# Attention with a mixture of experts: sparse tiles counted over seven rows of tokens instead of over pairs of rows

## The chip, the cores and the metric

One Trainium2 chip, one core. The time is that of one execution on the device, in microseconds (us). PE is the matrix engine (TensorE), with PEld for its weight loads, DVE the vector engine, ACT the scalar engine, POOL GpSimd, SP the engine that issues most DMAs. L12 is line 12 of the kernel file before the change.

## The reference, cut to what matters

The input has 8 rows of 512 tokens with 128 numbers each.

```python
x = x + attention(layernorm(x))      # 16 heads of 8; sin(30 * logits / sqrt(8)) in place of softmax
h = layernorm(x)
probs = sigmoid(h @ Wr.T + rb)       # 8 routed experts
scores, idx = top_k(probs, 2)        # each token takes two of them
cw = (one_hot(idx, 8) * scores[..., None]).sum(-2)
out = expert_shared(h)
for e in range(8):
    out = out + cw[..., e:e + 1] * expert_e(h)
x = x + out                          # expert(h) = (silu(h Wg) * (h Wu)) Wd, hidden width 256
```

## The kernel before, in words

**Slots.** Every engine walks the same list of slots a = 0, 1, 2, ..., and what it does in a slot is fixed when the program is built. A row of tokens has 32 slots (SLOTS); slots 0 to 255 are the attention of the rows 0 to 7, and row b + 1 starts at slot 32 (b + 1). In an even slot PE makes the scores of two slots (L635) and adds up values of an earlier pair (L648); in every slot ACT takes the sine (L885). What a row needs for the next one (normalization, projections, the stores and loads by which queries and keys are laid out anew) and for the mixture of the row before (residual, second normalization, the router's top two, ranking of the tokens) stands at slots within the row, written out by hand (S_STOREQ = 7, S_LOADQ = 12, S_STOREK = 14, S_LOADK = 20, S_XT2 = 16, S_PREFIX = 23, S_SCATTER = 27, ...). From slot 256 (TAIL) on there is only the mixture.

**Tiles.** The work of the experts is cut into tiles of 128 tokens. A tile has twelve matmuls of gate_up (L757 to L759: four pieces of three), then silu on ACT (L906), hid on DVE (L1190), its fp16 upper half (DVE L1197 or ACT L911) and lower half (POOL L1395 or DVE L1201), and six slots later six matmuls of down (L775 to L777). There are three kinds. Shared tiles: the shared expert, four per row; DVE adds the result to the row (L1220). Full tiles: row 7 (DENSE) goes through all eight experts without sorting, 32 tiles. Sparse tiles: rows 0 to 6, sorted by expert, so that a tile belongs to one expert.

**Sparse tiles.** The rows are taken in the groups (0, 1), (2, 3), (4, 5), (6,). For a group PE ranks the tokens per expert (ranks), DVE works out every token's two places (parts, places) and the expert of every tile (tile_experts). POOL scatters the tokens to these places in memory (scatter, L1403, one indirect DMA per 128 tokens and choice, from x_pack to x_sorted, which SP had cleared). SP loads them with DMA transposes, two tiles at a time (load_rows, L518). PE reads the experts of six tiles at a time into registers (look_up). Since every expert's part is rounded up to whole tiles, a group of two rows has 16 + 7 = 23 tiles, and the single row 8 + 7 = 15: 84. The result is copied (DVE L1211 or ACT L918) and stored by SP (store_y, L533). When all tiles of a group are stored, POOL gathers them back in the order of the tokens (gather, L1414), and DVE adds the two shares of each token to its row (combine, L1233: four operations per row and choice), after which SP stores the row.

**The planner.** plan() hands out slots in order: before TAIL each odd slot takes a sparse tile if one is due, else a shared one; from TAIL on every slot takes one. 76 tiles stand before TAIL (49 sparse, 27 shared), 72 after it (35 sparse, 5 shared, 32 full). gather_slots() and combine_slot() place the way back: row 0 is combined at slot 198, row 1 at 210, then at 275, 287, 306, 318 and 328; the last down stands at slot 333. In the tail ACT makes the upper half of hid (HI_ACT), POOL or DVE the lower (LO_DVE: the slots in which POOL gathers, and those near the end).

Of the kernel before, what the change touches and what calls it, by code (L numbers as in the profile page):

```python
# [15 lines left out]
P = 128  # L16
# [58 lines left out]
S_PREFIX, S_DISPATCH, S_SCATTER = 23, 24, 27  # L75

# [40 lines left out]
def plan():  # L117
# [54 lines left out]
def batches():  # L172
# [30 lines left out]
def gather_slots():  # L203

    taken = {scatter_slot(g, k) for g in range(len(ROUTE_GROUPS)) for k in range(SCATTERS[g])}
    out = []
    for g in range(len(ROUTE_GROUPS)):

        a, mine = Y_SLOT[LAST_RANK[g]] + 6, []
        while len(mine) < SCATTERS[g]:  # L210
            near = [a + d in taken for d in (-2, -1, 0, 1, 2)]
            if not (near[2] or near[0] and near[1] or near[1] and near[3] or near[3] and near[4]):
                mine.append(a)
                taken.add(a)
            a += 1
        out.append(mine)
    return out


GATHER_SLOT = gather_slots()  # L220
GATHERS_BEFORE = [sum(SCATTERS[:g]) for g in range(len(ROUTE_GROUPS))]


def combine_slot(g, row):
    last = GATHER_SLOT[g][2 * TT * (row + 1) - 1]
    if g == len(ROUTE_GROUPS) - 1:
        return last + 6

    return max(last + 8, TAIL + 16) if last + 8 >= TAIL else last + 8


END = max(END, combine_slot(len(ROUTE_GROUPS) - 1, 0) + 3)
# [5 lines left out]
_gathering = {a for slots in GATHER_SLOT for a in slots}  # L238
LO_DVE = [i for i in HI_ACT if HID_SLOT[i] + 1 in _gathering or GATHER_SLOT[-1][-1] <= HID_SLOT[i] <= GATHER_SLOT[-1][-1] + 3]
# [19 lines left out]
ROWS_AT, Y_AT = at(ROW_SLOT), at(Y_SLOT)  # L259
BATCH_AT = at([GU_SLOT[TILES.index((SPARSE, g, first, None))] - (1 if GU_SLOT[TILES.index((SPARSE, g, first, None))] > TAIL else 2) for g, first, _ in BATCHES])  # L260
# [32 lines left out]
def sine_attention_moe_kernel(nc, x, wq, bq, wk, bk, wv, bv, wo, bo, wgu, wd, wr, rb, ident, out):  # L293
    with ExitStack() as ctx:
# [12 lines left out]
        def dram(name, shape, dt):  # L307
# [32 lines left out]
        x_pack = [sb(f"x_pack{i}", [P, TT, 2 * DM], F16) for i in range(4)]  # L340
# [5 lines left out]
            x_pack[i][:, :, :].rearrange("p t n -> p (t n)").rearrange("p (j m) -> p j m", j=PAIRS) for i in range(4))  # L346
# [3 lines left out]
        xt = [sb(f"xt{i}", [P, 2, 2 * P], F16) for i in range(XT)]  # L350
# [24 lines left out]
        tile_no, started, passed = sb("tile_no", [P, MAXT]), sb("started", [P, MAXT, ROUTED]), sb("passed", [P, MAXT])  # L375
        lane = sb("lane", [P, P])
# [3 lines left out]
        x_sorted = [dram(f"x_sorted{i}", (MAXT * P, 2 * DM), F16) for i in range(2)]  # L380
        y_sorted = [dram(f"y_sorted{i}", (MAXT * P, DM), F32) for i in range(2)]
# [3 lines left out]
        zeroed, lanes, consts, table_step = sem("zeroed"), sem("lanes"), sem("consts"), sem("table_step")  # L385
# [1112 lines left out]
```

## Time and profile before

| what | value |
|---|---|
| median of 3 runs (lowest to highest) | 475.86 us (475.86 to 478.92) |
| profiled execution | 475.55 us |
| its span, first to last instruction | 473.58 us |
| mean granted TensorE clock | 0.992 |
| PE busy | 421.3 us (89%) |
| ACT, DVE, POOL busy | 355.9, 296.8, 241.1 us |

The span is what the trace shows; the 2 us around it belong to the execution's time. A busy PE is a sum over matmuls that overlap, so it is not PE at its peak. A group of instructions gives busy time and the mean duration of one, then the idle time of the engine before them and what ended it.

### The profile page before, as it was taken

Reading aid. Unit: us, or ns where it says so; the run is one execution under the profiler, and the core shown is the slowest. Engines: PE = TensorE matmul, PEld = TensorE weight load, DVE = VectorE, ACT = ScalarE, POOL = GpSimd, SP = SyncE. Lnnn points to the kernel's source line nnn. Section 1 sums busy time; section 2 is a strip of 40 time slices with the busy share of each in tenths; the row PEclk is TensorE's granted clock in tenths of the full one; section 3 lists DMA queues with packets and bytes.
Section 4 is the critical chain, followed back from the end, with each engine's and each line's share of the span. In section 5 each row is a group of like instructions: output and inputs, shape, how many; then the busy total and the mean of one; then the engine's idle time right before and its main releaser. Section 6 shows DMA issues by size and latency. Waiting matters only on the chain.

```text
span 473.6 us, 13125 instructions
## 1 busy us (share of the span) xinstructions
PE 421.3 (89%) x4648; PEld 223.8 (47%) x4648; DVE 296.8 (63%) x1045; ACT 355.9 (75%) x564; POOL 241.1 (51%) x322
## 2 busy tenths in 40 slices
PE   2889989989998999989999999889999988799872
PEld 1322223422423354545454445444544588799871
DVE  6857565524546254748765648675556488488994
ACT  1678989989888988778868886778788577676650
POOL 5361550310177242324866685326684787558851
PEclk9999999999999999999999999999999999999996
DMA  6028679826407523664245625962112255641220
GB/s 172 1 85 228 134 223 290 199 71 190 76 30 209 161 50 91 167 175 72 85 134 173 141 68 165 206 137 59 57 41 62 55 132 126 127 131 47 71 69 29
DMA packets 82480, 56.12 MB, mean 119 GB/s; under 512 B 29040, under 2 KB 76784, under 8 KB 82416
## 3 DMA queue, kind: packets, MB, share of 16 engines
q1 hardware_dynamic: 78112, 47.74, 39.0%
q0 software_dynamic: 3584, 7.35, 5.8%
q8 instruction: 38, 0.62, 0.6%
q10 hardware_dynamic: 720, 0.20, 0.2%
q14 instruction: 26, 0.21, 0.1%
HBM read 22.62 MB, written 27.13 MB: 105 GB/s over the span
## 4 chain that ended last, share of the span: by engine, by line
PE 56%; DVE 15%; issue 11%; ACT 10%; POOL 4%; DMA 2%; SPq 0%; ACTq 0%; DVEq 0%; POOLq 0%
PE o_ps L648 17%; PE score L635 9%; ACT attn L885 7%; PE g_ps L757 4%; PE g_ps L759 4%; PE g_ps L758 3%; PE d_ps L775 3%; DVE x_all L1233 3%; DVE hid L1190 2%; PE r_ps L661 2%; ACT gate L906 2%; POOL y_back L1414 2%; PE r_ps L611 2%; PE d_ps L776 2%; PE d_ps L777 2%
## 5 line engine op out<-in xcount | busy, mean ns | idle before, releaser
L885 ACT ACTIVATE attn<-score 128x1024 f32<-128x1024 f32 x256 | 248.9, 1027 | 20.6 <-PE score L635 20.1
L1395 POOL TENSOR_TENSOR hid_lo<-hid,hid_hi 128x256 f16<-128x256 f32 x108 | 75.8, 702 | 141.7 <-DVE hid_hi L1197 129.5
L648 PE MATMUL o_ps<-attn,vals 128*32 128x512 f32 x1024 | 136.4, 605 | 0.5 <-ACT o_t L892 0.5
L635 PE MATMUL score<-queries,keys 64*128 64x512 f16 x512 | 82.5, 382 | 12.6 <-ACT attn L885 11.1
L1190 DVE SCALAR_TENSOR_TENSOR hid<-g_ps,gate 128x256 f32<-128x256 f32 x102 | 43.1, 423 | 54.9 <-ACT gate L906 54.3
L906 ACT ACTIVATE gate<-g_ps 128x256 f32<-128x256 f32 x102 | 39.4, 387 | 45.1 <-PE g_ps L759 43.3
L775 PEld LDWEIGHTS d_ps<-w_hi,hid_hi 128*128 128x128 f16 x198 | 19.3, 97 | 60.1 <-issue 53.2
L757 PE MATMUL g_ps<-xt,w_hi 128*128 128x128 f16 x248 | 44.8, 219 | 1.2 <-DVE hid L1190 1.0
L758 PE MATMUL g_ps<-xt,w_hi 128*128 128x128 f16 x248 | 44.7, 219 | 0.0
L759 PE MATMUL g_ps<-xt,w_lo 128*128 128x128 f16 x248 | 44.7, 219 | 0.0
L635 PEld LDWEIGHTS score<-queries,keys 64*128 64x128 f16 x512 | 18.0, 93 | 55.8 <-ACT attn L885 35.9
L775 PE MATMUL d_ps<-w_hi,hid_hi 128*128 (+1 forms) x198 | 39.0, 223 | 5.6 <-issue 3.0
L648 PEld LDWEIGHTS o_ps<-attn,vals 128*32 128x32 f32 x1024 | 20.2, 108 | 47.4 <-issue 47.2
L776 PE MATMUL d_ps<-w_hi,hid_lo 128*128 (+1 forms) x198 | 38.5, 220 | 0.0
L777 PE MATMUL d_ps<-w_lo,hid_hi 128*128 (+1 forms) x198 | 38.5, 220 | 0.0
L911 ACT ACTIVATE hid_hi<-hid 128x256 f16<-128x256 f32 x70 | 29.0, 415 | 11.8 <-DVE hid L1190 11.4
L1380 POOL TENSOR_TENSOR rstd<-var_eps,minus_half 128x4 f32<-128x4 f32 x16 | 17.1, 1068 | 30.5 <-DVE var_eps L986 15.9
L757 PE MATMUL g_ps<-x_t,w_hi 128*128 128x128 f16 x160 | 29.0, 220 | 0.0
L759 PE MATMUL g_ps<-x_t,w_lo 128*128 128x128 f16 x160 | 28.9, 219 | 0.0
L758 PE MATMUL g_ps<-x_t,w_hi 128*128 128x128 f16 x160 | 28.9, 219 | 0.0
L1211 DVE COPY y_sb<-d_ps 128x128 f32<-128x128 f32 x47 | 13.4, 286 | 23.4 <-PE d_ps L777 23.2
L1390 POOL TENSOR_SCALAR w_hi<-y_back 128x128 f16<-128x128 f32 x54 | 16.5, 335 | 19.6 <-DMA y_back<-in_wd 19.6
(215 smaller groups left out, 985.7 us busy)
## 6 DMA issues: line engine op xcount, KB each, us to landing
y_sorted<-y_sb SPq DMA_DIRECT2D x84, 64.0 KB
q_four<-q_parts SPq DMA_DIRECT2D x14, 256.0 KB
queries<-q_four SPq DMA_DIRECT2D x14, 256.0 KB
k_four<-k_minus SPq DMA_DIRECT2D x14, 256.0 KB
keys<-k_four SPq DMA_DIRECT2D x14, 256.0 KB
x_sorted<-zeros SPq DMA_DIRECT2D x2, 1472.0 KB, 8.5
queries<-q_three SPq DMA_DIRECT2D x14, 192.0 KB
keys<-k_three SPq DMA_DIRECT2D x14, 192.0 KB
```

Of the source, the lines that this page charges most:

```text
L635: mm = pe.matmul(score[h][:, i, :], keys[b % 2][rows, 2 * j + h, kt * P:(kt + 1) * P], queries[b % 2][rows, 2 * j + h, :], start=True, sto ...
L648: mm = pe.matmul(o_ps[32 * i:32 * i + 32, :], vals[b % 2][:, kt, h:h + 32], attn[k % RING][:, i, :], start=(k == 0), stop=(k == UNITS - 1))
L757: pe.matmul(here, hi_part, hi, start=True, stop=False)
L758: pe.matmul(here, hi_part, lo, start=False, stop=False)
L759: mm = pe.matmul(here, lo_part, hi, start=False, stop=True)
L775: pe.matmul(here, hi, hi_part, start=(c == 0), stop=False)
L776: pe.matmul(here, lo, hi_part, start=False, stop=False)
L777: mm = pe.matmul(here, hi, lo_part, start=False, stop=(c == CH - 1))
L885: act.activation(attn[k % RING][:, 2 * (u % 2):2 * (u % 2) + 2, :], score[u % 2][:, :, :], ACT.Sin, scale=SIN_SCALE).then_inc(sined, 1)
L906: act.activation(gate[i % 2][:, :], gu_bank(i)[:, 0:HID], ACT.Silu, scale=UNSCALE).then_inc(gate_ready, 1)
L1190: dve.scalar_tensor_tensor(out=hid[i % HR][:, :], in0=gu_bank(i)[:, HID:2 * HID], scalar=UNSCALE * HSCALE, in1=gate[i % 2][:, :], op0=ALU. ...
L1395: pool.tensor_tensor(hid_lo[i % HB][:, :], hid[i % HR][:, :], hid_hi[i % HB][:, :], ALU.subtract).then_inc(lo_by_pool, 1)
```

## The change

Rows 0 to 6 become seven groups of one row, and an expert's part in memory is shared by all of them: row after row appends its tokens to the eight parts (begin, ends), and a tile is handed out once it is full. Only after row 6 the tiles that are not full are handed out too, with blank rows behind the last token (make_blanks, lay_blanks). So the parts are rounded up once: 2 x 4 x 7 + 7 = 63 sparse tiles, of which the plan hands out 1, 8, 8, 8, 8, 8 and 22 after the rows 0 to 6.

- The clearing of x_sorted goes. A row of x_sorted is 4 numbers longer (ROW): behind the token stand its place in the result and its second expert.
- DVE works out the queue of tiles for each row in four steps at slots apart (full_tiles at slot 31 of the row, queue_tiles and table_tiles 2 and 4 slots later, shares at slot 50), where tile_experts and shares stood in one row.
- SP reads the rows of up to eight tiles into registers (fetch_rows), and loads a tile at a time (load_rows): a transpose and, as a DMA of its own, the token numbers behind the tokens (ids, 8 bytes per token), both at addresses from a register. There are six buffers for tiles (XT) instead of three for pairs.
- For a tile's result DVE works out where each token's result belongs (find_homes, one operation), and POOL scatters it there with an indirect DMA (send_home) one slot after down, in place of SP's store_y and of POOL's gather.
- After the last sparse tile SP loads the results row by row (load_back, 512 KB each into three buffers, from slot 316 on), and DVE combines row 0 at slot 320, row 1 at 322, and so on to row 6 at 332. Before, these were spread.
- plan() gives 57 tiles before TAIL (41 sparse, 16 shared) and 70 after it (22 sparse, 16 shared, 32 full). Tiles per row of slots, rows 1 to 7: before 4, 4, 6, 16, 15, 16, 15; after 4, 5, 9, 12, 11, 8, 8. Sparse tiles now stand at odd slots from 15 of a row on, shared ones at 21 to 31 and 1 to 5. The tail starts with twelve shared tiles; from slot 272 to 303 two sparse tiles and a full one alternate; full ones follow.
- LO_DVE is now the sparse tiles of the tail (22 for 40); look_up takes eight tiles (BATCH) instead of six.

```diff
-ROUTE_GROUPS = [(0, 1), (2, 3), (4, 5), (6,)]
+ROUTE_GROUPS = [(j,) for j in range(ROWS - 1)]
-GTILES = [2 * TT * len(rows) + ROUTED - 1 for rows in ROUTE_GROUPS]
-XT, HR, HB, YR = 3, 5, 8, 6
-BATCH = 6
+TILES_BY = [2 * TT * (g + 1) - (ROUTED - 1) for g in range(GROUPS_ROUTED - 1)] + [2 * TT * GROUPS_ROUTED + ROUTED - 1]
+FIRST_TILE = [0] + TILES_BY
+GTILES = [TILES_BY[g] - FIRST_TILE[g] for g in range(GROUPS_ROUTED)]
+XT, HR, HB, YR, IDS = 6, 5, 8, 6, 16
+BACKS = 3
+BATCH = 8
...
-        if queue and queue[0][0] <= a:
+        if queue and queue[0][0] <= a and (queue is sparse or queue[0][1][1] < 4):
...
-        other = not ready
+        other = not ready or (a - TAIL) % 3 == 0
...
+def back_slot(j):
+    return Y_SLOT[-1] + 6 + (j if j < BACKS else 2 * (j - BACKS + 1) + 3)
 def combine_slot(g, row):
+    return Y_SLOT[-1] + 10 + 2 * g
...
+            def fetch_rows(g, first, end):
+                sync.wait_ge(tiles_known, g + 1)
+                lo = FIRST_TILE[g]
+                _, found = nc.values_load_multi_w_load_instructions(
+                    row_at[0:1, lo + first:lo + end], engines=[mybir.EngineType.SP], min_val=0, max_val=SORTED_ROWS - P,
...
+            def load_rows(r):
+                g = TILES[ROUTED_TILES[r]][1]
                 sync.wait_ge(scattered, scattered_by(g))
+                if g == GROUPS_ROUTED - 1:
+                    sync.wait_ge(blanked, 16 * ROUTED)
+                if r >= XT:
+                    sync.wait_ge(gu_done, ROUTED_TILES[r - XT] + 1)
+                if r >= IDS:
+                    sync.wait_ge(homes_ready, r - IDS + 1)
+                rows = bass.ds(row_of[r], P)
+                sync.dma_start_transpose(xt[r % XT][:, :, :], x_sorted[rows, 0:2 * DM]).then_inc(xt_loaded[r % XT], 16)
+                sync.dma_start(ids[r % IDS][:, :], x_sorted[rows, 2 * DM:ROW]).then_inc(xt_loaded[r % XT], 16)
...
+            def load_back(j):
+                if j == 0:
+                    for i in range(YR):
+                        sync.wait_ge(y_stored[i], 16 * len(range(i, ALL_TILES, YR)))
+                if j >= BACKS:
+                    sync.wait_ge(combined, j - BACKS + 1)
+                k = j % BACKS
+                sync.dma_start(y_back[:, k * 2 * TT:(k + 1) * 2 * TT, :].rearrange("p (t c) n -> p t c n", c=2),
+                               y_home[2 * SEQ * j:2 * SEQ * (j + 1), :].rearrange("(t p c) n -> p t c n", p=P, c=2)).then_inc(brought[k], 16)
...
+            def find_homes(r):
+                i = ROUTED_TILES[r]
+                numbers = ids[r % IDS][:, :].bitcast(F32)
+                dve.wait_ge(down_done, i + 1)
+                if r >= YR:
+                    dve.wait_ge(y_stored[r % YR], 16 * (r // YR))
+                dve.scalar_tensor_tensor(out=home[r % YR][:, :], in0=numbers[:, 1:2], scalar=table[:, 1, r:r + 1], in1=numbers[:, 0:1],
+                                         op0=ALU.is_equal, op1=ALU.add).then_inc(homes_ready, 1)
...
+            def send_home(r):
+                i = ROUTED_TILES[r]
+                pool.wait_ge(homes_ready, r + 1)
+                wait_read(pool, i)
+                pool.indirect_dma_start(out=y_home, out_offset=bass.IndirectOffsetOnAxis(ap=home[r % YR][:, 0:1], axis=0),
+                                        in_=y_sb[r % YR][:, :], in_offset=None).then_inc(y_stored[r % YR], 16)
```

## Rows read from the trace of the kernel before

**Rows 1.** Windows, half rows 3 to 7: length, then busy us (instructions) per engine

```profile
core 0: us, PE busy (x) PEld busy (x) DVE busy (x) ACT busy (x) POOL busy (x), PEclk, DMA share, GB/s
...
134.77:157.91 23.14, 20.77 (x156) 6.60 (x154) 9.78 (x36) 20.26 (x23) 17.57 (x17) 1.00 0.54 162
157.91:174.99 17.08, 16.54 (x190) 7.48 (x182) 8.90 (x43) 15.55 (x22) 4.56 (x6) 1.00 0.38 86
174.99:207.06 32.07, 29.68 (x312) 15.05 (x310) 17.51 (x55) 23.33 (x34) 8.94 (x11) 1.00 0.47 129
207.06:225.83 18.77, 18.46 (x231) 9.64 (x227) 13.40 (x64) 16.00 (x23) 7.30 (x10) 1.00 0.50 104
225.83:256.68 30.85, 29.65 (x312) 15.12 (x310) 21.49 (x61) 23.25 (x34) 22.68 (x25) 1.00 0.48 146
256.68:274.43 17.75, 17.22 (x204) 8.40 (x200) 9.52 (x45) 15.55 (x22) 12.28 (x15) 1.00 0.48 109
274.43:306.21 31.78, 29.67 (x312) 15.05 (x310) 20.43 (x65) 23.31 (x34) 18.71 (x21) 1.00 0.60 151
306.21:326.11 19.90, 18.65 (x231) 9.71 (x227) 13.85 (x60) 15.89 (x23) 7.16 (x10) 1.00 0.51 114
326.11:353.19 27.08, 26.23 (x296) 13.11 (x294) 16.22 (x50) 21.71 (x31) 19.68 (x23) 1.00 0.17 52
```

**Rows 2.** Windows, the tail: slots 256 to 271, 272 to 303, 304 to 319, 320 on

```profile
371.03:394.30 23.27, 20.24 (x331) 17.70 (x328) 16.75 (x55) 13.77 (x44) 18.43 (x23) 1.00 0.44 104
394.30:433.16 38.86, 34.49 (x580) 32.26 (x578) 27.92 (x81) 26.70 (x91) 25.59 (x31) 1.00 0.50 116
433.16:451.02 17.86, 16.58 (x292) 16.12 (x290) 17.13 (x50) 11.09 (x33) 15.16 (x17) 1.00 0.23 61
451.02:467.55 16.53, 11.19 (x178) 10.05 (x175) 16.13 (x48) 6.88 (x19) 7.45 (x9) 0.95 0.21 59
```

**Rows 3.** Windows of line L757 alone (PE, PEld), four matmuls a tile

```profile
442.00:452.05 10.05, 7.22 (x40) 3.94 (x41) 1.00 0.30 81
```

**Rows 4.** Timeline of PE: the first down after a look_up, with its wait

```profile
204.65 0.22 PE L775 MATMUL d_ps<-w_hi,hid_hi 128*128 x1 [1.33 <-issue]
```

**Rows 5.** Timeline of POOL and SP: scatters, a key store, transposes

```profile
331.80 0.96 POOL L1403 DMA_INDIRECT x_sorted<-x_pack,place2b  x1 [0.30 <-issue]
...
333.63 0.98 POOL L1403 DMA_INDIRECT x_sorted<-x_pack,place2a  x1 [0.17 <-issue]
...
354.09 0.99 POOL L1403 DMA_INDIRECT x_sorted<-x_pack,place2b  x1 [0.16 <-issue]
...
356.36 1.90 SPq L518 DMA_TRANSPOSE xt<-x_sorted  x1
...
250.07 0.43 SPq L472 DMA_DIRECT2D k_three<-k_parts  x1
...
259.86 3.81 SPq L518 DMA_TRANSPOSE xt<-x_sorted  x3
```

**Rows 6.** The chain that ended last, in order of time: a wait for a tile's data

```profile
400.86 3.94 DMA xt<-x_sorted
```

**Rows 7.** DMA issues: KB each, median us from issue to landing

```profile
x_sorted<-zeros SPq DMA_DIRECT2D x2, 1472.0 KB, 8.5
...
x_all<-in_x SPq DMA_DIRECT2D x8, 256.0 KB, 4.3
```

**Rows 8.** Timeline of DVE near the end; last line: the page's group of hid_lo

```profile
451.08 2.07 DVE L1233 SCALAR_TENSOR_TENSOR x_all<-y_back,share2a,x_all 128x128 f32<-128x128 f32 x4
453.07 0.34 DVE L1220 SCALAR_TENSOR_TENSOR x_all<-score,weight,x_all 128x128 f32<-128x128 f32 x1
453.33 0.41 DVE L1190 SCALAR_TENSOR_TENSOR hid<-score,gate 128x256 f32<-128x256 f32 x1
...
462.97 1.55 DVE L1233 SCALAR_TENSOR_TENSOR x_all<-y_back,share3a,x_all 128x128 f32<-128x128 f32 x4
...
464.71 1.13 DVE L1233 SCALAR_TENSOR_TENSOR x_all<-y_back,share3b,x_all 128x128 f32<-128x128 f32 x4
...
L1395 POOL TENSOR_TENSOR hid_lo<-hid,hid_hi 128x256 f16<-128x256 f32 x108 | 75.8, 702 | 141.7 <-DVE hid_hi L1197 129.5
```

More of the change, by code:

```diff
@@ L200 @@
 LAST_RANK = [RANK[LAST_TILE[SPARSE, g]] for g in range(len(ROUTE_GROUPS))]
[L203 to L221, printed above, removed]
-def combine_slot(g, row):
[L225 to L232, printed above, removed]
+def back_slot(j):
+    return Y_SLOT[-1] + 6 + (j if j < BACKS else 2 * (j - BACKS + 1) + 3)
+def combine_slot(g, row):
+    return Y_SLOT[-1] + 10 + 2 * g
+END = max(END, combine_slot(GROUPS_ROUTED - 1, 0) + 3)
 HI_ACT = [i for i, a in enumerate(HID_SLOT) if a >= TAIL + 2]
-_gathering = {a for slots in GATHER_SLOT for a in slots}
-LO_DVE = [i for i in HI_ACT if HID_SLOT[i] + 1 in _gathering or GATHER_SLOT[-1][-1] <= HID_SLOT[i] <= GATHER_SLOT[-1][-1] + 3]
+LO_DVE = [i for i in HI_ACT if TILES[i][0] == SPARSE]
 HI_DVE = [i for i in range(NT) if i not in HI_ACT]
@@ L521, in clear @@
[L521 to L533 removed]
+            row_of = {}
@@ new lines, in fetch_rows @@
+            def fetch_rows(g, first, end):
[3 more added lines that the diff above has]
+                    row_at[0:1, lo + first:lo + end], engines=[mybir.EngineType.SP], min_val=0, max_val=SORTED_ROWS - P,
+                    skip_runtime_bounds_check_because="no part has more rows than all tokens")
+                for k, value in enumerate(found):
+                    row_of[lo + first + k] = value
@@ new lines, in lay_blanks @@
+            def lay_blanks():
+                sync.wait_ge(blanks_ready, 1)
+                sync.wait_ge(blanks_known, 1)
+                _, found = nc.values_load_multi_w_load_instructions(
+                    blank_at[0:1, 0:ROUTED], engines=[mybir.EngineType.SP], min_val=0, max_val=SORTED_ROWS - ROUTED * P,
+                    skip_runtime_bounds_check_because="no part has more rows than all tokens")
+                for e, value in enumerate(found):
+                    n = ROUTED if e == ROUTED - 1 else 1
+                    sync.dma_start(x_sorted[bass.ds(value, n * P), :].rearrange("(k p) n -> p k n", p=P), blank[:, e:e + n, :]).then_inc(blanked, 16)
@@ L708, in look_up @@
             def look_up(g, first, end):
-                pe.wait_ge(experts_ready, g + 1)
+                pe.wait_ge(tiles_known, g + 1)
+                lo = FIRST_TILE[g]
                 _, found = nc.values_load_multi_w_load_instructions(
-                    expert[g][0:1, first:end], engines=[mybir.EngineType.PE], min_val=0, max_val=(ROUTED - 1) * P,
-                    skip_runtime_bounds_check_because="tile_experts clamps the table")
+                    expert_at[0:1, lo + first:lo + end], engines=[mybir.EngineType.PE], min_val=0, max_val=(ROUTED - 1) * P,
+                    skip_runtime_bounds_check_because="there are no other experts")
                 for k, value in enumerate(found):
@@ L1466, in _ @@
                     scatter(*which)
-                for which in gathers_at(a):
-                    gather(*which)
+                for r in Y_AT.get(a, ()):
+                    send_home(r)
+                if a == 4 * SLOTS:
+                    make_blanks()
 def kernel(L0_attn_x, L0_attn_Wq, L0_attn_bq, L0_attn_Wk, L0_attn_bk, L0_attn_Wv, L0_attn_bv, L0_attn_Wo, L0_attn_bo,
```

267 lines of the change are left out of this document (151 added, 116 removed).

## The prediction, made before the changed kernel was run

> **What bounds the kernel now.** I read the page first, then cut the span into half rows and tail pieces, then looked at single engines at the end.
>
> The two parts of the run have different limits. Slots 0 to 255 (the attention of eight rows, 18 to 371 us) are a loop between matmul and sine; PE and ACT are both near full in it, and the half-row windows [rows 1] show what one more tile costs. The first half of row 3 (slots 0 to 17) has no tile and takes 23.14 us; those of rows 4 and 5 have nine each and take 32.07 and 30.85, so a tile costs 0.99 and 0.86 us; I use 0.9. In the second halves a tile is cheaper, and a row in which tokens are ranked pays a little: row 4 with seven tiles and a ranking takes 18.77 us, row 5 with six and none 17.75.
>
> The tail (371 to 474 us) is read in four windows [rows 2]. Back to back a tile costs PE 1.0 us (40 first matmuls, four a tile, in 10.05 us [rows 3]), but PE holds that pace only in part. In slots 304 to 319 DVE is busy 17.13 of 17.86 us, and from slot 320 to the end 16.13 of 16.53: the end of the run is DVE's, which adds the gathered results to the rows (combine, L1233), reads the tiles' results (L1220) and makes hid (L1190).
>
> **The change part by part.** The working is against the profiled execution, 475.55 us with a span of 473.58; it stands 0.3 us below the median 475.86, so no correction is made.
>
> *Main loop.* The planner gives it 57 tiles for 76. First halves, by tiles: row 2 none to 1; row 3 none to 2; rows 4 and 5 nine to 5 each; rows 6 and 7 nine to 2 each. Rows 2 and 3 gain cost, +0.9 and +1.8. Rows 4 and 5 fall to 23.14 + 5 x 0.9 = 27.6, which is -4.4 and -3.2. Row 6 falls from 31.78 to 24.9, -6.9. Row 7 loses 7 x 0.9 = 6.3. Sum -18.1. Second halves: rows 1, 3 and 5 get a ranking, and row 3 one tile more (17.08 to 18.8); +0.9, +1.7, +0.9; row 6 loses the combine in its middle and a tile (19.90 to 18.3, -1.6). Sum +1.9. Together **-16.2 us**.
>
> What it adds there: PE's register loads (look_up) come once per row at slot 13 of the row, six in the main loop, eight registers each. A look_up of six cost PE up to 1.33 us where nothing covered it [rows 4]; at slot 13 the sum of values stands in front of it. Between 0 and 8 us in all; I take +1.5.
>
> POOL gets 41 scatters of results (send_home) in the main loop in place of SP's stores, and a row's eight token scatters in every row. Five send_homes fall between those scatters. One indirect DMA holds POOL 0.98 us plus up to 0.30 of issue [rows 5], 1.28. Before, POOL began the scatter of slot 4 of row 7 at 333.63, where slot 4 would start by 326.11 + 5.7 = 331.8: 1.8 us late. Five send_homes are 6.4 us, of which some 1.5 fill gaps, so the last scatter (slot 5, nominally 7.0 us into the row) starts at 7.0 + 1.8 + 4.9 = 13.7. SP's transpose followed the last scatter's start by 2.27 us (354.09 to 356.36), and data came 3.94 us after the issue of a transpose [rows 6]: 13.7 + 2.3 + 3.9 = 19.9. The first sparse matmul is due at slot 15, 19.4 us into a row without early tiles. So some 0.5 to 1 us late in rows 4 to 7, between 0 and 3 each; with the blank rows that POOL writes once (make_blanks, near 2 us by its size) I take +4. The new DVE work per row (some 36 small operations for 22 per two rows, and one find_homes a tile) is less than the hid work that leaves, and no tile waits behind it; 0, at most 1 a row. **Main loop -10.7.**
>
> *SP.* It drops 84 stores, and loads one tile instead of two per transpose. A tile costs it a transpose (three in 3.81 us, 1.27), a small load (a key store took 0.43 [rows 5]) and address steps that no row shows: between 1.7 and, with 0.3 for each of two DMAs, 2.3 us; I take 2.0. In a row, six such pairs, the query loads, key stores (4 x 0.43 each), two more pairs and the key loads end near 16 + 12 + 1.7 + 1.7 + 4 + 1.7 = 37.1, land 4.3 us later [rows 7], and the next row starts at 43 to 45. Covered by 1 to 3 us; that cover is gone at 2.2 us a tile.
>
> *Tail to slot 320.* 70 tiles for 72, in another order. Slots 256 to 271 hold twelve shared tiles, three send_homes and four scatters: as before, 0 (-2 to +3). Slots 272 to 303 hold two sparse tiles and one full tile by turns. POOL needs 2 x 1.28 + 0.70 per three slots, 1.09 a slot, 34.8 us; SP can begin near slot 265 and has until the last sparse tile, less the landing, 39.5 us for 22 tiles: 1.7 us a tile is in time, 2.0 is 4.5 us late, 2.3 is 11. So the piece takes 34.8 to 46; at 2.0 it takes 39.3, for 38.86 before. Slots 304 to 319 lose a combine: 16.7 for 17.86. **-0.7 (-6 to +7).**
>
> *The end.* All seven rows are combined from slot 320 on: 56 operations where 16 stand in that window now. Four alone take 1.13 us, 0.26 apart; beside one POOL hid_lo 1.55; beside hid_lo and a gather 2.07 [rows 8]. So 56 x 0.26 = 14.6, and eight hid_lo of POOL meet them at 0.42 to 0.94; 0.5, near the half without a gather, gives 4.0. Reads 12 x 0.26 = 3.1 and hid 6 x 0.33 = 2.0 (durations 0.34 and 0.41, 0.08 of each overlapped, as in a combine). First hid 1.9 us after slot 320. The rows come back in loads of 512 KB: 256 KB took 4.3 us and 1472 KB 8.5 [rows 7], so 5.2. The last send_home leaves POOL near slot 315 (six hid_lo and five send_homes in seven slots), lands 2.3 later, so the first load is 1.4 us late. 14.6 + 4.0 + 3.1 + 2.0 + 1.9 + 1.4 = 27.0 for 16.53, +10.5, and the last store is 256 KB instead of 64, near +1. Bounds: with no meeting and no lateness +5; with 0.94 a meeting and loads 4 us late +18. **+11.5.**
>
> That DVE and POOL hold each other up is read from the rows: the halves [rows 8] differ by 0.42 with a hid_lo beside, while hid and reads keep their 0.41 and 0.34. The Trainium skill (SBUF — State Buffer, "SBUF: two separate sides") calls it an exclusive lock: a DVE operation with two SBUF inputs and a GpSimd operation that reads SBUF shut each other out for the whole instruction. By that rule each of the eight meetings costs the whole hid_lo, 0.70 us [rows 8], and the end is 1.6 us longer than in my sum.
>
> **Sum:** -10.7 - 0.7 + 11.5 = +0.1; 475.55 + 0.1 = **475.6 us**. The gain of the main loop is given back at the end. The run can be told from no change beyond about 1%, that is below 471.1 or above 480.6.
>
> **Rivals.**
> *The rows' data are in time (faster).* If POOL's scatters finish earlier, or the first half has slack, the main loop keeps -16.2; then SP also has more start in the tail (-4) and combines meet POOL seldom (+9.5): -10.7, 464.8 us. For it: in the profile transposes are waited for in few places, and half-row times come from measured rows. Against: five more POOL DMAs sit exactly between the scatters. Decided by whether the first sparse tile of a row waits.
>
> *SP becomes the bound (slower).* SP issues everything in order, now two DMAs with computed addresses per tile. At 2.5 us a tile the 22 tiles of the tail take 55 us, 15.5 late, of which my sum has 4.5; +11 there. In rows 4 to 7 the key loads come 4 us later, which uses up the cover and some 0.5 us a row beyond it, +2: 475.6 + 13 = 488.6 us. It decides from 2.2 us a tile. For it: 1.27 us for a transpose is a measured floor. Against: transposes and small DMAs now follow each other without gaps.
>
> *PE falls to its lower clock (slower).* In the end PE would work 1.0 of each 2.2 us. The granted clock was 1.00 until the last stretch and 0.95 in its mean [rows 2], after waits of PE for DVE: 1.2 GHz in place of 2.4. At 1.2 GHz a tile is 2.0 us, just under DVE's pace, so only the chain through PE at the turn lengthens: +5, 480.6 us. The Trainium skill (TensorE: Matmul & The Clock Gate, "Part 1") says that an idle array is clocked at half rate; the trace agrees for that last stretch.
>
> That the change does not shed its tiles is no rival: their number is fixed by the plan.
>
> **How the numbers follow.** Chances: forecast 0.37, in time 0.33, SP 0.22, lower clock 0.08. The forecast's own spread is 5 us: 0.06 of it lies below -1%, 0.06 above +1%, 0.25 between. In time: 0.29 below, 0.04 between. SP: 0.20 above, 0.02 between. Clock: 0.04 on each side of +1%. Faster 0.35, same 0.35, slower 0.30. Range from just under the first rival, 463, to the second, 489; the forecast alone 469 to 482.
>
> **What would show it.** Row windows: rows 6 and 7 near 43 and 39 us, slot 256 near 360 us. PE's waits for xt in rows 4 to 7: under 1 us each, or the first rival (none). SP's spacing of tile loads in the tail: 2.0 us right, over 2.2 the second rival. Between slot 320 and the last combine 27 us with DVE nearly always busy; if DVE there waits for y_back for more than 2 us, or the piece takes 20 us, the end is mis-sized. The forecast is wrong if slot 256 comes before 353 or after 368.

## The result, and the profile after

The changed kernel is slower: 492.78 us in the median of ten runs (490.51 to 496.38) against 476.35 for the kernel before in its ten, a ratio of 1.035 with the interval 1.031 to 1.038. The span of its profiled execution is 491.2 us, 17.6 longer than before. Lines such as L531 are from here on those of the changed kernel.

The pieces, from the windows of both profiles (slot 256 begins where the last sine ends; the end runs to the last record):

| us | before | changed | difference | forecast |
|---|---|---|---|---|
| to slot 256 | 371.03 | 372.79 | +1.8 | -10.7 |
| slots 256 to 271 | 23.27 | 25.61 | +2.3 | 0 |
| slots 272 to 303 | 38.86 | 47.35 | +8.5 | +0.4 |
| slots 304 to 319 | 17.86 | 17.62 | -0.2 | -1.2 |
| slot 320 to the end | 22.56 | 27.79 | +5.2 | +11.5 |

The main loop gained nothing, the tail lost much more than forecast, and the end lost half of what I gave it. First the half rows of rows 4 to 7, cut as in [rows 1]: length, then busy us and instructions of PE, PEld, DVE, ACT and POOL, the granted clock, DMA share and GB/s.

```profile
180.55:213.12 32.57, 26.41 (x246) 11.41 (x244) 21.64 (x65) 21.93 (x30) 21.31 (x21) 1.00 0.21 62
213.12:234.43 21.31, 18.39 (x221) 9.22 (x217) 13.64 (x71) 16.04 (x23) 10.67 (x13) 1.00 0.73 172
234.43:261.86 27.43, 26.07 (x246) 11.53 (x244) 19.46 (x64) 21.90 (x28) 17.08 (x19) 1.00 0.24 69
261.86:285.97 24.11, 20.30 (x207) 9.86 (x203) 12.91 (x66) 15.73 (x23) 11.39 (x14) 0.86 0.58 143
285.97:311.79 25.82, 22.82 (x186) 8.26 (x186) 15.93 (x57) 20.98 (x26) 13.72 (x14) 1.00 0.27 78
...
331.00:354.57 23.57, 19.61 (x170) 6.48 (x168) 10.27 (x43) 19.10 (x22) 12.78 (x14) 1.00 0.16 43
```

The first half of row 4 has lost four tiles, and PE is busy 26.4 us in it instead of 29.7 [rows 1], yet it lasts 32.57 us. POOL's busy time there is 21.3 us in 21 instructions. The second half of row 5 lasts 24.11 us for 17.75 before, and its granted clock is 0.86. What POOL does at the turn of row 4, from its timeline:

```profile
182.52 0.98 POOL L1479 DMA_INDIRECT x_sorted<-x_pack,place2a  x1 [0.16 <-issue]
183.81 0.96 POOL L1487 DMA_INDIRECT y_home<-y_sb,home  x1 [0.30 <-issue]
184.79 0.72 POOL L1472 TENSOR_TENSOR hid_lo<-hid,hid_hi 128x256 f16<-128x256 f32 x1
...
188.19 1.00 POOL L1487 DMA_INDIRECT y_home<-y_sb,home  x1 [0.30 <-issue]
189.19 3.37 POOL L1493 MEMSET y_back<- 128x3900 f16 x1
192.63 0.28 POOL L1495 IOTA y_back<- 128x15 f32 x1
...
201.37 0.98 POOL L1479 DMA_INDIRECT x_sorted<-x_pack,place2b  x1 [0.17 <-issue]
```

Scatters (L1479), send_homes (L1487) and hid_lo (L1472, the lower half of hid, for which PE's downs wait) follow each other with gaps of 0.3 us at most, and the blank rows (L1493, L1495) stand in the middle. The last scatter begins 20.8 us after the row (180.55), where I had forecast 13.7; in rows 5, 6 and 7 it is 16.4, 13.2 and 12.7. PE's waits from 180 to 213 us (engine, line, releaser: us in total, times, longest):

```profile
PE d_ps L797 <- POOL hid_lo L1472: 3.9, 3, 1.4
PE g_ps L779 <- DMA ids<-x_sorted: 1.4, 1, 1.4
```

Behind POOL stands SP. Its timeline for row 5, from the first sparse tile to the seventh:

```profile
253.29 1.20 SPq L531 DMA_TRANSPOSE xt<-x_sorted  x1
...
266.51 0.45 SPq L488 DMA_DIRECT2D queries<-q_three  x1
...
271.43 2.01 SPq L531 DMA_TRANSPOSE xt<-x_sorted  x1
273.63 0.44 SPq L532 DMA_DIRECT2D ids<-x_sorted  x1
```

It begins 2.5 us after the last scatter (250.81) and has no gap over 0.3 us from there on. The seventh tile's data are under way at 273.6, and PE waited 2.99 us for them, until 277.46. In that wait the granted clock falls; windows around it:

```profile
270.00:274.00 4.00, 4.00 (x43) 1.48 (x40) 1.93 (x11) 3.41 (x5) 1.86 (x3) 1.00 1.07 317
274.00:277.00 3.00, 0.46 (x10) 0.29 (x6) 1.25 (x8) 0.79 (x1) 1.43 (x2) 0.92 0.69 167
277.00:280.00 3.00, 2.54 (x20) 1.52 (x24) 0.59 (x2) 0.88 (x2) 0.00 (x0) 0.50 0.61 151
280.00:283.00 3.00, 3.00 (x21) 1.34 (x16) 1.88 (x12) 1.44 (x2) 2.59 (x3) 0.50 0.91 181
```

PE is busy again, at 1.2 GHz instead of 2.4, for some 6 us: the wait is paid about twice. This second half takes 24.11 us, and 18.18 in e6 below, where neither the wait nor the low clock is there: 5.9 us, of which 2.99 are the wait. The tail's windows, as in [rows 2]:

```profile
372.79:398.40 25.61, 20.49 (x306) 18.06 (x299) 20.42 (x83) 10.92 (x31) 21.18 (x26) 0.93 0.28 77
398.40:445.75 47.35, 35.54 (x574) 33.50 (x572) 31.11 (x88) 25.00 (x83) 24.11 (x28) 0.96 0.25 53
445.75:463.37 17.62, 16.60 (x291) 16.08 (x289) 11.98 (x34) 11.67 (x37) 14.66 (x20) 1.00 0.22 71
463.37:491.16 27.79, 11.44 (x159) 9.59 (x156) 24.42 (x77) 5.90 (x17) 7.02 (x10) 0.76 0.61 180
```

The 2.3 us more of slots 256 to 271 are not a wait for a tile's data. The longest wait of PE there is for hid, which stands on DVE behind the table of the 22 tiles and the row's normalization:

```profile
385.37 0.22 PE L779 MATMUL score<-x_t,w_hi 128*128 128x128 f16 x1 [2.42 <-DVE hid L1258]
```

In slots 272 to 303 no engine is near full, while SP's timeline has no hole over 0.6 us:

```profile
393.51 1.20 SPq L531 DMA_TRANSPOSE xt<-x_sorted  x1
394.91 0.42 SPq L532 DMA_DIRECT2D ids<-x_sorted  x1
395.60 1.17 SPq L531 DMA_TRANSPOSE xt<-x_sorted  x1
...
426.98 2.38 SPq L531 DMA_TRANSPOSE xt<-x_sorted  x1
429.55 0.44 SPq L532 DMA_DIRECT2D ids<-x_sorted  x1
430.26 1.17 SPq L531 DMA_TRANSPOSE xt<-x_sorted  x1
...
441.46 1.17 SPq L531 DMA_TRANSPOSE xt<-x_sorted  x1
```

From one transpose to the next it is 2.06 us in most cases, and 2.75 to 3.27 in five of the 21, where a DMA is held at its issue as the one at 426.98; 441.46 - 393.51 over 21 is 2.28 us. The last of these tiles starts on PE at 444.73. In the end, from DVE's timeline:

```profile
469.66 1.54 DVE L1301 SCALAR_TENSOR_TENSOR x_all<-y_back,share1a,x_all 128x128 f32<-128x128 f32 x4
...
487.29 1.14 DVE L1301 SCALAR_TENSOR_TENSOR x_all<-y_back,share6b,x_all 128x128 f32<-128x128 f32 x4
```

DVE goes from one half row to the next with reads and hid between them, and waits for nothing: half a combine takes 1.12 to 1.14 us alone and 1.54 beside one hid_lo, as in [rows 8].

### The profile page after: what moved, and what is told of

Same layout as the page of the kernel before. It is cut to its first block, busy times and chain, and to the rows that moved or that the text cites. A ratio compares the mean times of both kernels' runs of the same rounds, so it can differ in the third digit from the quotient of the medians.

```text
span 491.2 us, 12688 instructions
## 1 busy us (share of the span) xinstructions
PE 409.1 (83%) x4273; PEld 207.5 (42%) x4273; DVE 315.2 (64%) x1198; ACT 345.1 (70%) x527; POOL 248.2 (51%) x335
## 4 chain that ended last, share of the span: by engine, by line
PE 28%; SPq 18%; issue 14%; DVE 13%; POOL 12%; ACT 7%; DMA 6%; DVEq 0%; ACTq 0%; POOLq 0%
SPq L531 11%; PE o_ps L670 8%; PE score L657 5%; ACT attn L907 5%; POOL y_home L1487 4%; POOL x_sorted L1479 4%; SPq L532 4%; DMA ids<-x_sorted 4%; DVE x_all L1301 3%; POOL hid_lo L1472 3%; PE g_ps L779 1%; SPq L488 1%; DVE hid L1258 1%; DVE x_all L1288 1%; PE g_ps L781 1%
## 5 line engine op out<-in xcount | busy, mean ns | idle before, releaser
L1472 POOL TENSOR_TENSOR hid_lo<-hid,hid_hi 128x256 f16<-128x256 f32 x105 | 73.2, 703 | 156.7 <-DVE hid_hi L1265 126.4
L1487 POOL DMA_INDIRECT y_home<-y_sb,home x63 | 62.3, 990 | 17.2 <-issue 14.8
L928 ACT ACTIVATE gate<-g_ps 128x256 f32<-128x256 f32 x82 | 31.6, 385 | 42.5 <-PE g_ps L781 41.0
L779 PE MATMUL g_ps<-xt,w_hi 128*128 128x128 f16 x208 | 38.7, 223 | 11.9 <-DMA ids<-x_sorted 11.9
L797 PE MATMUL d_ps<-w_hi,hid_hi 128*128 (+1 forms) x160 | 32.3, 226 | 9.2 <-DVE x_all L1288 4.2
L780 PE MATMUL g_ps<-xt,w_hi 128*128 128x128 f16 x208 | 38.5, 222 | 0.0
L928 ACT ACTIVATE gate<-score 128x256 f32<-128x256 f32 x45 | 17.2, 382 | 27.2 <-PE score L781 26.1
L799 PE MATMUL d_ps<-w_lo,hid_hi 128*128 (+1 forms) x160 | 31.9, 224 | 0.0
L798 PE MATMUL d_ps<-w_hi,hid_lo 128*128 (+1 forms) x160 | 31.9, 224 | 0.0
L1258 DVE SCALAR_TENSOR_TENSOR hid<-score,gate 128x256 f32<-128x256 f32 x45 | 18.9, 421 | 17.8 <-ACT gate L928 15.5
L779 PEld LDWEIGHTS g_ps<-xt,w_hi 128*128 x208 | 20.7, 99 | 22.5 <-issue 12.3
L779 PE MATMUL score<-x_t,w_hi 128*128 128x128 f16 x136 | 25.7, 225 | 3.4 <-DVE hid L1258 3.4
L1457 POOL TENSOR_TENSOR rstd<-var_eps,minus_half 128x4 f32<-128x4 f32 x16 | 17.1, 1070 | 22.1 <-DVE var_eps L1008 13.7
```

The costliest lines, as they stand in the source:

```text
L779: pe.matmul(here, hi_part, hi, start=True, stop=False)
L780: pe.matmul(here, hi_part, lo, start=False, stop=False)
L797: pe.matmul(here, hi, hi_part, start=(c == 0), stop=False)
L928: act.activation(gate[i % 2][:, :], gu_bank(i)[:, 0:HID], ACT.Silu, scale=UNSCALE).then_inc(gate_ready, 1)
L1258: dve.scalar_tensor_tensor(out=hid[i % HR][:, :], in0=gu_bank(i)[:, HID:2 * HID], scalar=UNSCALE * HSCALE, in1=gate[i % 2][:, :], op0=ALU. ...
L1472: pool.tensor_tensor(hid_lo[i % HB][:, :], hid[i % HR][:, :], hid_hi[i % HB][:, :], ALU.subtract).then_inc(lo_by_pool, 1)
```

## The experiments

Two theories of the lost gain: **POOL's queue** (send_homes and blank rows stand between the scatters, so a row's data and the hid_lo behind them are late) and **SP's queue** (two DMAs a tile are more than SP can issue in the time). For the end: DVE, or the transfers. Each kernel is the changed one with the edit shown. Slot 256 and the four pieces of the tail, from windows of each profile; the ratio is to the kernel before, timed on the same chip:

| kernel | slot 256 at | 256 to 271 | 272 to 303 | 304 to 319 | end | median | ratio (interval) |
|---|---|---|---|---|---|---|---|
| changed | 372.79 | 25.61 | 47.35 | 17.62 | 27.79 | 492.78 | 1.035 (1.031 to 1.038) |
| e1_blanks_early | 369.00 | 25.59 | 46.16 | 17.73 | 27.79 | 489.62 | 1.030 (1.027 to 1.032) |
| e2_home_late | 360.85 | 30.94 | 39.47 | 17.52 | 27.78 | 478.35 | 1.007 (1.004 to 1.009) |
| e3_ids_act | 372.70 | 25.74 | 35.77 | 19.01 | 27.79 | 482.50 | 1.014 (1.011 to 1.016) |
| e4_no_ids | 363.17 | 25.59 | 33.80 | 18.74 | 27.78 | 471.16 | 0.991 (0.989 to 0.994) |
| e5_combine_act | 372.66 | 25.56 | 46.52 | 17.98 | 22.13 | 486.68 | 1.023 (1.017 to 1.029) |
| e6_spread | 357.63 | 25.13 | 45.70 | 17.65 | 27.77 | 476.24 | 1.000 (0.997 to 1.003) |
| e7_three | 359.23 | 25.11 | 35.89 | 18.91 | 27.79 | 469.06 | 0.985 (0.982 to 0.988) |
| e8_four | 358.87 | 25.13 | 35.81 | 18.87 | 22.96 | 463.59 | 0.973 (0.970 to 0.976) |
| e9_all_ids_act | 362.83 | 25.11 | 35.62 | 18.95 | 22.93 | 467.25 | 0.980 (0.976 to 0.984) |

**e1: the blank rows made earlier.**

```diff
-                if a == 4 * SLOTS:
+                if a == 2 * SLOTS + 10:
                     make_blanks()
```

> The changed kernel with the blank rows made in row 2 (slot 74) instead of at slot 128, nothing else. In the changed kernel the memset and iota hold POOL from 189.2 to 192.9 us, between the scatters of row 2's tokens, and PE's downs of three early shared tiles stood waiting for POOL there (1.39, 1.28, 1.21 us). Theory POOL's queue (late scatters and late hid_lo set the rows): the last scatter of row 4 comes about 3.7 us earlier, the three waits go, row 4 falls from 53.9 to about 50 us, and the run by 3.5 to 4 us, to about 489. Theory SP's queue (two DMAs a tile set the rows and the tail): SP starts earlier but its 24 us of work in a row stay; row 4 loses 1 us or less of its own, run 492.

Measured 489.62, the 489 of POOL's queue: slot 256 comes 3.8 us earlier, near the 3.65 us that memset and iota held POOL. Row by row it is not what that theory said. Row 4 falls from 53.9 only to 51.4 us: its last scatter is still at 17.3 us, and PE still waits for its seventh tile, 1.97 us. Row 5 falls from 51.5 to 48.1, and row 6 rises from 45.0 to 47.7, with a wait of 2.24 us for a tile's data and the lower clock after it. How the loss divides among these rows changes from kernel to kernel: e3 below, whose edit lies in the tail alone, has 53.6, 48.9 and 46.7 us, with slot 256 at 372.70. So e1 shows the sum of 3.8 us, and no row's share of it.

**e2: the send_homes held back until a row's last scatter.**

```diff
-Y_SLOT = [D_SLOT[i] + 1 for i in ROUTED_TILES]
+LAST_SCATTERS = [scatter_slot(g, SCATTERS[g] - 1) for g in range(GROUPS_ROUTED)]
+def home_slot(a):
+    late = [b for b in LAST_SCATTERS if b - 10 <= a <= b]
+    return late[0] + 1 if late else a
+Y_SLOT = [home_slot(D_SLOT[i] + 1) for i in ROUTED_TILES]
```

> The changed kernel with the send_homes that fall among a row's scatters held back until the last scatter (five a row). Theory POOL's queue: in rows 4 to 7 and after them the last scatter comes 4 to 6 us earlier (row 5: 16.4 to about 11 us after the row's start, tail 17.3 to about 12), no tile of slot 15 waits, slot 256 comes about 5 us earlier and the first tile of the tail's 22 about 5 us earlier: 482 to 485 us. Theory SP's queue: SP still needs 2.0 to 2.2 us a tile, so the waits for the seventh tile of a row stay, slot 256 moves by 2 us or less; the tail's loads start earlier by what the scatters gain, and still take 48 us: 487 to 490.

Measured 478.35, more than either theory said. The last scatters come 4 to 6 us earlier as expected (rows 4 to 7: 14.5, 12.2, 8.9, 6.6 us after the row), but the main loop gains 11.9 us and not 5. PE's waits for a tile's data in the changed kernel, from the start of row 4 to slot 256:

```profile
PE g_ps L779 <- DMA ids<-x_sorted: 8.9, 6, 3.0
```

In e2 there is none of them in these rows, no wait for hid_lo either (3.9 us before), and no stretch at the lower clock. Since hid_lo stood behind the send_homes too, this run shows the price of the send_homes in that place, late data and late hid_lo together, and does not part the two. In slots 256 to 271 the edit costs 5 us, as POOL's timeline shows:

```profile
377.79 1.30 POOL L1496 DMA_INDIRECT y_home<-y_sb,home  x1 [0.16 <-issue]
...
383.18 0.96 POOL L1496 DMA_INDIRECT y_home<-y_sb,home  x1 [0.31 <-issue]
384.16 3.79 POOL L1481 TENSOR_TENSOR hid_lo<-hid,hid_hi 128x256 f16<-128x256 f32 x6
```

Five send_homes in a row stand ahead of six hid_lo, and PE waited 5.0 us for the first. In that time SP, which began its 22 tiles at 380.16 for 393.51, got ahead; that is why slots 272 to 303 take 39.5 us. Its mean spacing is still 2.23.

**e3: the tail's token numbers through ACT's queue.**

```diff
+            def load_ids(r):
+                act.wait_ge(homes_ready, r - IDS + 1)
+                act.dma_start(ids[r % IDS][:, :], x_sorted[bass.ds(ids_of[r], P), 2 * DM:ROW]).then_inc(ids_loaded[r % IDS], 16)
...
-                sync.dma_start(ids[r % IDS][:, :], x_sorted[rows, 2 * DM:ROW]).then_inc(xt_loaded[r % XT], 16)
+                if r not in IDS_ACT:
+                    sync.dma_start(ids[r % IDS][:, :], x_sorted[rows, 2 * DM:ROW]).then_inc(xt_loaded[r % XT], 16)
```

> The changed kernel with the token numbers of the tail's 22 tiles loaded through ACT's queue (22 registers loaded on ACT, 22 DMAs issued there) instead of SP's. Theory SP's queue: the spacing of SP's transposes in the tail falls from 2.18 us in the mean to 1.4 to 1.6, slots 272 to 303 fall from 47.4 to 38 to 40 us, the run by 7 to 9 us to about 484. Theory POOL's queue (send_home and hid_lo, 1.09 us a slot, and the late start): the spacing falls, PE then waits for other things, the piece stays over 45 us, run 491 or more.

Measured 482.50, as SP's queue has it. SP's timeline from 400 us on is one group of transposes, 1.58 us from one to the next (1.53 in the mean of the 22; in the changed kernel it is 2.28, not the 2.18 of the expectation):

```profile
398.77 17.33 SPq L541 DMA_TRANSPOSE xt<-x_sorted  x11
```

Slots 272 to 303 take 35.77 us, a little above the 34.8 that I had worked out for POOL alone. The Trainium skill (Perfetto Trace Analysis, "DMA Optimizations") says that where the issuing engine is full of DMA slices, dividing the DMAs among engines that can issue them may help; this run agrees, with 11.6 us in this piece. 1.4 us of them are given back in slots 304 to 319, and e9 shows what such a load can cost on ACT.

**e4: no token numbers at all.**

```diff
-                sync.dma_start(ids[r % IDS][:, :], x_sorted[rows, 2 * DM:ROW]).then_inc(xt_loaded[r % XT], 16)
...
-                dve.scalar_tensor_tensor(out=home[r % YR][:, :], in0=numbers[:, 1:2], scalar=table[:, 1, r:r + 1], in1=numbers[:, 0:1],
-                                         op0=ALU.is_equal, op1=ALU.add).then_inc(homes_ready, 1)
+                dve.scalar_tensor_tensor(out=home[r % YR][:, :], in0=step_home[:, 0:1], scalar=float(P * r), in1=step_home[:, 1:2],
+                                         op0=ALU.add, op1=ALU.add).then_inc(homes_ready, 1)
```

> The changed kernel without the DMAs of token numbers (all 63 left out); a tile's results go to 128 rows of the result memory that depend on the tile alone, so what is left out is sending each result to its own token's place. Everything else, the scatters too, has the same count. Theory SP's queue: as with the numbers on ACT in the tail (38 to 40 us for slots 272 to 303), and in rows 4 and 5 the waits for the first and the seventh tile shrink (1.4 + 1.6 and 0.6 + 3.0 us now), slot 256 about 4 us earlier: 480 us. Theory POOL's queue: first tiles wait as before since the scatters are as late; slot 256 within 2 us of 372.8, run 489 or more.

Measured 471.16, beyond what SP's queue had promised. This kernel does not send the results to their tokens' places; a send_home holds POOL as long as before (0.997 us in the mean for 0.990). The tail does as in e3, 2 us better still in slots 272 to 303. The main loop gains 9.6 us although the last scatters are as late as before (20.8 and 16.9 us in rows 4 and 5): SP now needs 13 us from a row's first tile to its seventh instead of 17 to 18, and PE's waits for tiles' data in rows 4 to 7 fall from 8.9 to 2.8 us. So the two queues stand in series, scatter then load, and shortening either heals the same waits: the gains of e2 and e4 in the main loop are not two gains (e6 and e9 below).

**e5: the combine's second half divided.**

```diff
+                if c:
+                    dve.wait_ge(scaled, j + 1)
...
+                    dve.tensor_tensor(rows, rows, back[:, :, 1, :], ALU.add).then_inc(combined, 1)
...
+            def scale_back(j):
...
+                    ins = act.activation(part, part, ACT.Copy, scale=share[j][1][:, t:t + 1])
```

> The changed kernel with the combine's second half divided: ACT scales the four tiles of a row's second share in place, DVE adds them in one operation of 128x512 instead of four; the first half stays. In all runs so far the piece from slot 320 to the end took 27.8 us, whatever lay before. Theory DVE sets the end: a second half falls from 1.12 to 1.54 us to about 0.6, seven times, so the piece falls by 4 to 5 us to about 23 and the run to 488. Rival, the transfers set the end (seven loads of 512 KB and the stores of 256 KB, SP's issue of three loads took 8.92 us): the piece stays at 26.5 or more, run 491 or more.

Measured 486.68: DVE sets the end. A second half takes 0.68 us alone and 0.74 to 0.89 beside a hid_lo, and the piece falls by 5.7 us, 3.9 of it in the second halves themselves; the first halves now meet fewer hid_lo:

```profile
466.48 0.83 DVE L1314 TENSOR_TENSOR x_all<-x_all,y_back 128x512 f32<-128x512 f32 x1
...
469.46 0.68 DVE L1314 TENSOR_TENSOR x_all<-x_all,y_back 128x512 f32<-128x512 f32 x1
```

The 8.92 us that I had read as SP's issue of three loads are mostly a wait: each load takes 0.36 to 0.54 us to issue, and the third waits 7.5 us for the first row's combine, since it takes that row's buffer.

**e6: e1, and the send_homes ten slots on.**

```diff
-    return late[0] + 1 if late else a
+    return a + 10 if late else a
```

> The changed kernel with the blank rows made in row 2, and the send_homes that fall among a row's scatters moved ten slots on, so that they keep their spacing of two slots and don't form a block. Theory POOL's queue: the gains of both edits add up in rows 4 to 7 (slot 256 at 357 to 360 us), and slots 256 to 271 take 25 us again instead of 30.3 since no hid_lo stands behind five send_homes: 470 to 472. Rival, SP's queue takes over: SP needs 2.1 us a tile in the tail, so that what slots 256 to 271 gain is lost in slots 272 to 303 (44 us or more): 475 to 478.

Measured 476.24. Half of each theory: slot 256 at 357.63 and 25.1 us for slots 256 to 271, as POOL's queue has it, but 45.7 us for slots 272 to 303, as its rival has it. I had expected 470 to 472. PE waits in rows 4 to 7 for no tile's data and no hid_lo here. Rows 4 and 5 in their halves, and slots 272 to 303:

```profile
180.56:208.33 27.77, 26.18 (x246) 11.55 (x244) 19.79 (x68) 22.00 (x29) 18.16 (x19) 1.00 0.27 75
208.33:227.42 19.09, 18.23 (x221) 9.22 (x217) 13.35 (x67) 16.06 (x23) 10.46 (x13) 1.00 0.84 185
227.42:254.94 27.52, 26.16 (x246) 11.55 (x244) 19.55 (x68) 22.01 (x28) 17.93 (x19) 1.00 0.27 76
254.94:273.12 18.18, 17.45 (x207) 8.50 (x203) 12.44 (x66) 15.67 (x22) 9.58 (x12) 1.00 0.75 179
...
382.76:428.46 45.70, 35.33 (x574) 33.19 (x572) 31.20 (x88) 25.16 (x83) 26.45 (x31) 0.96 0.26 56
```

**e7: e6 and e3 together**, no further edit.

> As with the blank rows in row 2 and the send_homes ten slots on, and besides the tail's token numbers through ACT's queue. If SP's queue is still what the tail waits for once the scatters are early, slots 272 to 303 fall to 35 to 36 us as they did with that edit alone, and the run by 4 to 8 us against the same kernel with the numbers on SP; if POOL's late scatters were all of it, the two are within 1 us of each other. I expect 466, below the kernel before.

Measured 469.06, where I expected 466. Slots 272 to 303 go from 45.70 to 35.89, 9.8 us; 1.3 us are given back in slots 304 to 319, and 1.6 at the very start. The first sine is at 19.20 instead of 17.59: ACT's load of a bias (bq_s) lands at 10.49 us for 8.52 in e6, and ACT's first steps stand behind it. In all four kernels with token numbers on ACT (e3, e7, e8, e9) it lands at 9.8 to 10.9, in the others at 7.5 to 9.5; why it lands later is open.

**e8: e7 and e5 together.**

> The three edits together (blank rows in row 2, send_homes ten slots on, the tail's token numbers through ACT) and the divided combine. The edits stand at different places, so their gains should add: if the divided combine gives 4 to 5 us alone, it gives them here too, 462. If ACT, which now scales, loads numbers and makes silu, comes late at the end, it gives 2 us or less.

Measured 463.59: the gains add. With these four edits the shared parts are 2.7% faster than the kernel before.

**e9: e8 with all token numbers through ACT.**

```diff
-IDS_ACT = [r for r, i in enumerate(ROUTED_TILES) if GU_SLOT[i] >= TAIL]
+IDS_ACT = list(range(ALL_TILES))
```

> The four edits together, and now the token numbers of the 41 tiles before slot 256 go through ACT's queue as well. It asks whether SP's queue still holds the rows up once the scatters are early. With the four edits PE waited in no row for a tile's data, so I expect slot 256 within 1 us of 359.5, or up to 3 us later since ACT, which is near full in rows 6 and 7, issues eight DMAs and loads eight registers more per row: 463 to 466. If SP's queue were still late in rows 4 and 5, slot 256 would come 2 us earlier or more: 461.

Measured 467.25, 3.7 us slower than e8. Slot 256 comes 4.0 us later, 0.9 of it at the start and the rest in rows 3 to 7. No row is shorter for it (row 4 47.03 for 47.04), and already in e8 PE waits in rows 4 to 7 for no tile's data: once the scatters are early, SP holds no row up any more.

## Why the prediction was wrong

I forecast no change, and the kernel is 3.5% slower. By the steps of the prediction:

- **Tiles, -16.2, and look_ups, +1.5: right.** Where POOL's queue is mended (e6), slot 256 stands at 357.63; 371.03 - 16.2 + 1.5 is 356.3. What the look_ups cost by themselves no run shows. The first halves of rows 4, 5, 6 and 7 were forecast as 27.6, 27.6, 24.9 and 20.8 and take 27.77, 27.52, 26.17 and 22.00 there.
- **"So some 0.5 to 1 us late in rows 4 to 7 ... I take +4": the step that failed first.** It is 372.79 - 357.63 = 15.2 us. The 13.7 us of the last scatter are right for rows 6 and 7 (13.2, 12.7), which have few tiles, and wrong for row 4 (20.8) and row 5 (16.4). I had taken one row of before, [rows 5], for all. In row 4 the blank rows, put at 2 us "by its size" without a row for it, took 3.65 in the middle of the scatters, and hid_lo of the shared tiles at slots 129 to 133 stand in the same queue, for which PE's downs wait. I also looked only at the first tile of a row. SP begins when the last scatter is done and needs 17 to 18 us to the seventh, and it is there that PE waited longest, 1.57 us in row 4 and 2.99 in row 5.
- **SP, "I take 2.0", and the tail, -0.7: the second.** The tail is +10.6, of which 8.5 lie in slots 272 to 303 and are SP's. A transpose alone takes 1.17 us, less than the 1.27 that I had called a floor, but plain spacing is 2.06 and the mean 2.28, and the first of the 22 loads comes 4.9 us ahead of slot 272 (393.51 to 398.40), where I had allowed SP to begin near slot 265. From the first load to the last 48.0 us, then 3.3 to the last tile's start, less 4.9, and one slot of 1.0: 47.4. The late first load is POOL's and SP's queue in series again, since the last scatter (390.05) sets it; the rate is SP's own, and weighs more: with early scatters (e6) the piece is 45.70, with the token numbers on ACT (e3) 35.77. The 2.3 us of slots 256 to 271, inside the range given for them, are neither queue's. PE waited there 2.42 us for hid behind DVE's new work on the queue of tiles, of which I had written for the rows that no tile waits behind it. That cause is read from the wait alone: the piece takes 25.1 us or more in every kernel of the table, and no edit bears on it.
- **The end, +11.5: mechanism right, size too big.** It is +5.2. From slot 320 to the last combine 25.1 us for the forecast 27.0 (the loads were in time, 1.4 of it). The larger part, 4.3 of the 6.3 us, is the last term: I had let the last store end a microsecond later than before, and the run ends 2.7 us after the last combine, where the kernel before needed 6.0 after its last read. Those 6.0 were not a store. SP is past its last store 1.6 us after issuing it (467.58 to 469.14), and the end waits for a DRAIN, which stands at the end of POOL's program, from 463.30 to 473.35; after the change POOL's DRAIN is over at 481.15, long before the last store. The lines, before and after:

```profile
L294 POOLq DRAIN  x1: 10050/10050/10050, 463.3 to 463.3; - x1
L294 SPq COMPARE_BRANCH  x1: 33/33/33, 469.1 to 469.1; - x1
...
L282 POOLq DRAIN  x1: 2718/2718/2718, 478.4 to 478.4; - x1
```

  So, by this one trace of it, some 4 us of each difference to the kernel before, e8's too, come from this DRAIN and not from tiles. Why it took 10 us is open.
- **The rivals.** "SP becomes the bound" gave 488.6 us, and its condition, 2.2 us a tile, was met by 2.28; it is where most of the tail's loss lies, as e3 shows. It had only 0.22, and it had nothing of POOL's lateness: in e6, where SP is the bound and POOL is mended, the run is 476.24. That 488.6 comes within 4.2 us of the measured time is in part luck, since the end came 6.3 us cheaper than in its sum. "The rows' data are in time" did not come about: the first sparse tile waits 1.45, 0.60 and 1.70 us in rows 4, 5 and 7. "PE falls to its lower clock" was placed wrongly. At the end the clock is lower, and costs nothing: the piece is 27.77 to 27.79 us in seven kernels whose granted clock there is 0.69 to 0.76. It cost where I did not look, after long waits for data: in row 5, and in the tail, where it was 0.53 from 409.60 to 413.20.
- **The meeting of DVE and POOL: the price was right, what I made of the rule too dear.** A half row beside one hid_lo takes 0.42 us more, in the end after the change as in [rows 8], and hid_lo itself 0.78 instead of 0.67. One such meeting:

```profile
468.22 0.78 POOL L1472 TENSOR_TENSOR hid_lo<-hid,hid_hi 128x256 f16<-128x256 f32 x1 [1.53 <-ACT hid_hi L933]
468.39 0.76 DVE L1301 SCALAR_TENSOR_TENSOR x_all<-y_back,share0b,x_all 128x128 f32<-128x128 f32 x1
```

  An operation of a combine takes 0.34 us alone; this one ends 0.15 us after hid_lo does, and so do the others that meet one. The Trainium skill (SBUF — State Buffer, "SBUF: two separate sides") calls the pair of ports an exclusive lock, held by whichever starts first for its whole instruction; these rows agree with that. My 0.70 a meeting left out that hid_lo starts while the DVE operation before (468.13 to 468.47) is under way, so that the next one loses only 0.42.

## What to carry to other kernels

An operation added to a queue that is served in order is priced by what stands behind it in that stretch, row by row with its own neighbours, and then by what the next queue makes of the delay: here scatters on POOL, loads on SP and PE stood in series, and what was late beyond the slack came out as waits of PE. Of a group of loads look at the last one, not at the first. When two queues in series are both late, mending one can heal waits that seemed the other's (e4), and the other then sets the time where it is the slower (e6, e7).

## What the runs showed of the hardware that I had not expected

- The blank rows held up DVE too, not only POOL. DVE's timeline beside the memset (189.19 to 192.56):

```profile
189.46 0.17 DVE L1226 SCALAR_TENSOR_TENSOR row_at<-table,tile_row 128x8 int32<-128x8 f32 x1
189.54 3.04 DVE L1227 TENSOR_SCALAR expert_at<-table 128x8 int32<-128x8 f32 x1
189.62 2.97 DVE L1288 SCALAR_TENSOR_TENSOR x_all<-d_ps,x_all 128x128 f32<-128x128 f32 x1
```

  The TENSOR_SCALAR takes 0.17 us in the median; here it lasted 3.04, until the memset was done, and the operations behind it queued. In e1 its longest is 0.20, and the memset, now from 109.79 to 113.13, holds a CAST that takes 0.43 in the median:

```profile
109.78 3.63 DVE L1053 CAST k_parts<-kf 128x512 f16<-128x512 f32 x1 [1.09 <-ACT kf L900]
```

  Not every operation is held: the first line's ran during the memset in 0.17. The Trainium skill (the section named above) lets a GpSimd operation shut out a DVE operation in a two-port mode for the whole instruction, and one with two SBUF inputs only if the GpSimd operation reads SBUF. The first line, with two SBUF inputs beside a memset, agrees with that; whether the TENSOR_SCALAR and the CAST ran in a two-port mode no row shows.
- A transpose DMA takes SP 1.17 us to issue in most cases, and 1.9 to 2.4 in four of the tail's 22, with nothing waited for in the profile; without the small DMAs between them (e4) some are still held, and the mean spacing is 1.49 against 1.36 plain. Why is open.
- In a wait of 2.99 us the granted clock fell to 0.50 and stayed there for 6 us of work, in the middle of a run whose clock was 1.00. The Trainium skill (TensorE: Matmul & The Clock Gate, "Part 1") calls the half clock the default, which activity lifts; these windows agree.
- A DRAIN on POOL at the end of the program took 10.05 us in the kernel before, and 2.7 to 3.2 in the others, where it ended before the last store.
